# Last feed-forward of a four-layer block: earlier first products, half of the magnitudes in PSUM

**Profiler page.** One profiled execution on the slowest core, in us unless ns is written; L12 is line 12 of the kernel. 1 busy time (PEld: TensorE's weight loads), 2 busy tenths in 40 slices (PEclk: granted clock), 3 DMA queues, 4 the chain that ended last, 5 costly groups with the idle time before them and its releaser, 6 DMA issues.

```text
span 1058.5 us, 30008 instructions
## 1 busy us (share of the span) xinstructions
PE 891.5 (84%) x11463; PEld 693.8 (66%) x11481; DVE 874.2 (83%) x2299; ACT 679.1 (64%) x1740; POOL 579.1 (55%) x691
## 2 busy tenths in 40 slices
PE   8999999999999962699959999988889999634443
PEld 5888879988887841466638888844458777412222
DVE  5998988878899974256649999869979999799997
ACT  5888864368777730245437888868867788544553
POOL 6444402253457677222178888235653788667644
PEclk9999999999999976799979999969999999755565
DMA  8680000000000011465311111000000000000000
GB/s 219 130 308 3 2 2 2 2 2 2 3 17 28 27 39 51 127 181 155 104 37 35 32 33 33 7 1 1 2 2 3 2 2 3 1 5 16 15 21 25
DMA packets 60527, 44.43 MB, mean 42 GB/s; under 512 B 15196, under 2 KB 55781, under 8 KB 59366
## 3 DMA queue, kind: packets, MB, share of 16 engines
q1 hardware_dynamic: 55718, 34.09, 11.1%
q0 software_dynamic: 4096, 8.34, 2.8%
q10 hardware_dynamic: 576, 0.13, 0.1%
HBM read 23.73 MB, written 18.87 MB: 40 GB/s over the span
## 4 chain that ended last, share of the span: by engine, by line
PE 54%; DVE 19%; POOL 11%; issue 9%; ACT 3%; DMA 1%; DVEq 1%; POOLq 0%; SPq 0%; ACTq 0%
PE ps L777 9%; PE ps L735 8%; PE ps L708 6%; PE ps L618 4%; POOL big L1248 3%; PE ps L749 3%; PE ps L821 3%; PE ps L812 3%; PE ps L813 3%; PE ps L528 3%; DVE rowmax L1976 2%; POOL slots L1264 2%; PE ps L672 2%; PE ps L628 2%; DVE big L1848 2%
## 5 line engine op out<-in xcount | busy, mean ns | idle before, releaser
L1976 DVE TENSOR_REDUCE rowmax<-ps 128x16 f32<-128x1024 f32 x128 | 155.4, 1214 | 24.9 <-PE ps L708 23.8
L1982 DVE TENSOR_TENSOR sm<-ps,rowmax 128x512 f32<-128x512 f32 x256 | 164.9, 686 | 3.4
L1084 ACT ACTIVATE pr<-ps 128x512 f32<-128x512 f32 x256 | 139.0, 595 | 43.6 <-PE ps L777 39.0
L777 PE MATMUL ps<-cst,sm 128*128 128x128 f32 x1024 | 140.1, 277 | 12.2 <-DVE sm L1982 9.7
L735 PE MATMUL ps<-vbd,pr 128*64 128x18 f32 x4096 | 141.6, 212 | 0.6 <-ACT pr L1084 0.5
L735 PEld LDWEIGHTS ps<-vbd,pr 128*64 128x64 f32 x4096 | 133.9, 138 | 5.2 <-ACT pr L1084 1.6
L777 PEld LDWEIGHTS ps<-cst,sm 128*128 128x128 f32 x1024 | 112.1, 141 | 27.7 <-issue 19.0
L1407 POOL TENSOR_SCALAR xn<-x_sb,mv_all,rstd_all 128x128 f32<-128x128 f32 x122 | 97.5, 799 | 36.2 <-PE ps L672 29.0
L963 ACT ACTIVATE qbd<-ps,bqp,cst 128x128 f32<-128x128 f32 x256 | 104.9, 465 | 5.9 <-PE ps L688 2.1
L1248 POOL DMA_INDIRECT big<-expert_out,row_g x64 | 68.4, 1069 | 38.5 <-DMA expert_out<-xn_all 22.8
L1264 POOL DMA_INDIRECT slots<-xn_all,row_s x64 | 64.8, 1013 | 34.4 <-DVE sm L1982 18.2
(11 more groups left out here) (314 smaller groups left out, 2353.6 us busy)
## 6 DMA issues: line engine op xcount, KB each, us to landing
slots<-hT SPq DMA_DIRECT2D x8, 1024.0 KB, 12.0
sm<-slots SPq DMA_DIRECT2D x32, 256.0 KB, 3.2
expert_out<-xn_all SPq DMA_DIRECT2D x16, 256.0 KB, 3.0
ew<-in_L_ffn_w SPq DMA_DIRECT2D x24, 128.0 KB, 2.7
out<-x_sb SPq DMA_DIRECT2D x32, 64.0 KB, 1.5
slots<-xn_all,row_s POOLq DMA_INDIRECT x64
big<-expert_out,row_g POOLq DMA_INDIRECT x64, 2.7
x_sb<-in_x SPq DMA_DIRECT2D x1, 512.0 KB, 4.5
```

What stands on the lines that cost most here:

```text
L777: last = nc.tensor.transpose(turned[b][:, r * P:(r + 1) * P], sm[x][:, c:c + P], ident)
L1084: nc.scalar.activation(pr[y][:, b, :], turned[b], ACT.Exp, scale=SCALE).then_inc(p_ready[y], 1)
L1976: v.tensor_reduce(row3, sc, AX.X, ALU.max).then_inc(rowmax_ready[x], 1)
L1982: v.tensor_tensor(sm[x][:, :].rearrange("p (r g k) -> p r g k", r=RG, k=S)[:, part], sc[:, part], row3[:, part].unsqueeze(3).broadcast_to( ...
```

**Timings so far.**

| | value |
|---|---|
| time, median of 3 runs (lowest to highest) | 1060.05 us (1058.45 to 1060.27) |
| the profiled execution: its time, its span | 1060.33 us, 1058.5 us |
| busy share PE, DVE, ACT, POOL | 84%, 83%, 64%, 55% |
| mean granted TensorE clock | 0.901 |
| last scores of the attention subtracted (DVE L1982) | 907.10 to 908.39 us |
| silu table load in the drain (ACT L959) | 910.23, 1.28 us long |
| TensorE turns pair 0, idle before ended by DVE x_sb L1636 | 914.63 us |
| gate product of pair 14, of pair 15 (DVE L1820) | 1030.76, 1038.33 us |
| a scaling on GpSimd beside VectorE's last rounds (POOL L1278) | 1047.55, 1.93 us long |
| magnitudes in float32 on POOL (L1341, 128x512) | 1.50 us each |
| last residual (DVE L1858) | 1055.07 us |

**Task.**

```python
def fake_quant_nvfp4(x, global_scale):
    xb = x.reshape(sh[:-1] + (sh[-1] // BLOCK, BLOCK))
    amax = jnp.max(jnp.abs(xb), axis=-1, keepdims=True)
    sc = jnp.clip(amax / FP4_MAX * global_scale, 0.0, FP8_MAX)
    sc8 = sc.astype(jnp.float8_e4m3fn).astype(jnp.float32)
    dq = sc8 / global_scale
    ...
    a = jnp.clip(jnp.abs(xb) / safe_dq, 0.0, FP4_MAX)
    q = jnp.sign(xb) * _FP4_VALS[jnp.digitize(a, _FP4_MIDS)]
    return (q * dq).reshape(sh)
...
x = x + jnp.tanh(g_xattn[3]) * _L3_xattn_ref(_layernorm(x), ctx, ctx, ...)
gate_out = nvfp4_linear(x, gate_w, s_in[0])      # x: layernorm of the line above
up_out = nvfp4_linear(x, up_w, s_in[0])
hidden = jax.nn.silu(gate_out) * up_out
x = x + jnp.tanh(g_ffn[3]) * nvfp4_linear(hidden, down_w, s_in_down[0])
```

**Patch.** The first pair's transposes and products go from step T+2 to step T, its gates and its measuring to step T+1. The scratch of the block scales goes to the bank that holds the outputs, so that one bank is free for the magnitudes of each pair's first half; the second half's stay in SBUF. Lift and lowering are done half by half. The side magnitudes become bfloat16, and in the drain ScalarE computes them at the end of a step.

```diff
-FP4_WEIGHT_STEPS, MEASURE_STEPS, ROUND_STEPS = 16, 7, 3
+FP4_WEIGHT_STEPS, MEASURE_STEPS, ROUND_STEPS = 16, 7, 4
...
-        side_m = zero[:, 2 * SIDE * D:3 * SIDE * D]
+        side_m = zero[:, 2 * SIDE * D:5 * SIDE * D // 2].bitcast(BF16)
...
-        outputs = bank(1, 3)[:, P:(1 + NS) * P].rearrange("p (s d) -> p s d", s=NS)
-        fp4_ps = bank(1, 2)[:, 0:3 * (HW // Q16)].rearrange("p (n b) -> p n b", n=3)
+        outputs = bank(1, 3)[:, 0:NS * P].rearrange("p (s d) -> p s d", s=NS)
+        fp4_m = [bank(1, 2), late[:, 3 * HW:3 * HW + F2]]
+
+        def fp4_ps(g):
+            first = NS * P if g > 0 else 0
+            return bank(1, 3 if g > 0 else 2)[:, first:first + 3 * (HW // Q16)].rearrange("p (n b) -> p n b", n=3)
...  # TensorE, attention
+                    if l == 3 and t == T:
+                        pe.wait_ge(side_steps, side_count(0, SIDE_STEPS))
+                        turn_quantised(1, 0, side_q)
...
-                    if l == 3 and t == T + 2:
-                        pe.wait_ge(side_steps, SIDE_STEPS)
-                        turn_quantised(1, 0, side_q)
+                    if l == 3 and t == T:
                         lift_first(FFN3, (2, 3))
...  # TensorE, feed-forward
+                    if ph == 0:
+                        pe.wait_ge(quant_step[1], inverses_found(h))
...  # ScalarE
+                    if l == 3 and t == T + 1:
+                        gates3(0)
+                    if l == 3 and t < T and side_at(t, 7) is not None:
                         side_sizes_of(side_at(t, 7))
...
                     if l == 3 and t == T:
+                        empty_quantised(FFN3, 0)
                         load_table(ACT.Silu)
-                    if l == 3 and t == T + 2:
-                        empty_quantised(FFN3, 0)
-                        gates3(0)
                     if l == 3:
+                        if t >= T and side_at(t, 7) is not None:
+                            side_sizes_of(side_at(t, 7))
                         side_rows_of(t)
...  # VectorE
+                if done is not None:
+                    for s in range(NS):
+                        dve.wait_ge(y_ready[s], IT * FFN3 + done + 1)
                 link(v.tensor_reduce(top, blocks(src, Q16), AX.X, ALU.max, apply_absolute_value=True))
...
-                    link(v.scalar_tensor_tensor(r[:, part], m[:, part], 1.5 * 2.0 ** 22, r[:, part], ALU.max, ALU.add), n == 1)
-                if g > 0:
-                    dve.wait_ge(q_ready[1], g)
-                link(v.scalar_tensor_tensor(b, m, 1.5 * 2.0 ** 22, r, ALU.max, ALU.subtract))
+                    link(v.scalar_tensor_tensor(r[:, part], m[n], 1.5 * 2.0 ** 22, r[:, part], ALU.max, ALU.add))
+                    if g > 0 and n == 0:
+                        dve.wait_ge(q_ready[1], g)
+                    link(v.scalar_tensor_tensor(b[:, part], m[n], 1.5 * 2.0 ** 22, r[:, part], ALU.max, ALU.subtract))
                 v.tensor_scalar(b, b, 6.0, -6.0, ALU.min, ALU.max).then_inc(rounded, 1)
...
-                if h is not None:
-                    measure_group(h)
+                if h is not None and h > 0:
+                    measure_group(h, done)
...
+                if l == 3 and t == T + 1:
+                    measure_group(0, None)
```

More of the change, by code:

```diff
@@ L44, with side_count @@
 SIDE_LEAST, SIDE_DIVIDED, SIDE_LOWERED, SIDE_STEPS = 5, 6, 9, 11
+def side_count(m, n):
+    return SIDE_STEPS * m + n
 BATCHES = ((0, 8), (8, 16), (16, 22), (22, 27), (27, 32))
@@ L272, in flamingo @@
         fp4_in = [late[:, p * HW:(p + 1) * HW] for p in range(2)]
-        fp4_r, fp4_m = [late[:, 2 * HW:3 * HW], q_r[:, 0:HW]], late[:, 3 * HW:4 * HW]
+        fp4_r = [late[:, 2 * HW:3 * HW], q_r[:, 0:HW]]
         fp4_b = [late[:, 4 * HW:4 * HW + HW // 2].bitcast(BF16), q_b[:, 0:HW]]
@@ L901, in ffn3 @@
                 if px is not None:
-                    pe.wait_ge(side_steps, SIDE_STEPS * (px * NS // SIDE + 1))
+                    pe.wait_ge(side_steps, side_count(px * NS // SIDE, SIDE_STEPS))
                     turn_quantised(1, px * XW, side_q)
@@ L995, in side_rows_of @@
                         if m > 1:
-                            act.wait_ge(side_steps, SIDE_STEPS * (m - 2) + SIDE_LOWERED)
+                            act.wait_ge(side_steps, side_count(m - 2, SIDE_LOWERED))
                         for s in range(NS):
@@ L1003, in side_sizes_of @@
             def side_sizes_of(m):
-                act.wait_ge(side_steps, SIDE_STEPS * m + SIDE_DIVIDED)
+                act.wait_ge(side_steps, side_count(m, SIDE_DIVIDED))
                 nc.scalar.activation(side_m, side_x[m % 2], ACT.Abs, scale=2.0 ** 22).then_inc(side_sizes, 1)
@@ L1013, in magnitudes @@
                         act.wait_ge(quotients[1], 2 * g + n + 1)
-                    m = lifts[:, n, :] if last else fp4_m[:, part]
+                    m = lifts[:, n, :] if last else fp4_m[n]
                     nc.scalar.activation(m, fp4_r[last][:, part], ACT.Abs, scale=2.0 ** 22).then_inc(lifted, 1)
@@ L1068, in half @@
                         return
-                    if l == 3 and side_at(t, 7) is not None:
+                    if l == 3 and t == T + 1:
+                        gates3(0)
+                    if l == 3 and t < T and side_at(t, 7) is not None:
                         side_sizes_of(side_at(t, 7))
@@ L1317, in side_step @@
                 ins.then_inc(side_steps, 1)
-                pool.wait_ge(side_steps, SIDE_STEPS * m + n)
+                pool.wait_ge(side_steps, side_count(m, n))
             def side_deviations(m):
@@ L1809, in side_measured, with measure_group @@
                 if side_at(u, 6) is not None:
-                    dve.wait_ge(side_steps, SIDE_STEPS * side_at(u, 6) + SIDE_LEAST)
+                    dve.wait_ge(side_steps, side_count(side_at(u, 6), SIDE_LEAST))
                     v.reciprocal(side_s[:, 6, :], side_s[:, 5, :]).then_inc(side_tops, 1)
-            def measure_group(g):
+            def measure_group(g, done):
                 src = fp4_in[g % 2]
                 link = counted(quant_step[1], inverses_found(g) - MEASURE_STEPS)
-                top, magic, least = (fp4_ps[:, n, :] for n in range(3))
+                top, magic, least = (fp4_ps(g)[:, n, :] for n in range(3))
                 share, total, sc8, inv = (fp4_s[:, n, :] for n in (0, 1, 2 + g % 3, 5 + g % 2))
```

**Forecast.** The prediction took VectorE to bound the kernel in the last feed-forward, at 7.57 us a round without GpSimd's rounding. Its terms, 0 + 3 - 4 = -1 us, gave 1059.0 us, range 1055.5 to 1062.3.

**Effect.** Run time went up by 0.70%.

The changed kernel takes 1064.93 us (median of 11 runs, 1062.61 to 1073.46) against 1059.34 us before (11 runs, 1057.03 to 1060.50). The ratio is 1.0070, 95% interval 1.0045 to 1.0095: slower by 0.7%, some 5.6 us by the medians. Eight of the eleven runs lie between 1062.61 and 1065.65 us, three between 1071.42 and 1073.46. Two more executions on record, not among the eleven, took 1061.83 us (the profiled one) and 1070.65.

The account below looks back on a forecast made before the run.

Parts of the forecast that it names:

- the sum itself: Last feed-forward: start 0, four half operations +3 us, contention given back -4 us, together -1 us.
- The start: Start of the last feed-forward: the 4 us won on pair 0's gate product are given back before pair 1's, 0 gained.
- Four half operations in place of two halves and a whole: Lift and lowering in the last feed-forward's rounds: 0.2 us more in each of 15 rounds, 3 us lost.
- Contention with GpSimd given back: Lifts and lowering in the last feed-forward's rounds: of 8.9 us lost to GpSimd, an estimated 4 us come back.
- The other side: Feed-forward rounds: contention stays on SBUF halves, waiting for GpSimd's scaling opens gaps; only 1 us comes back, time 1062.5 us.

**Why the prediction was wrong.**

It forecast a gain of about 1 us on the 1060.05 us of the first three runs (1059.0, range up to 1062.3); the kernel takes 1064.93 us against 1059.34, slower by 0.7%.

The main cause of the slowdown is a hold-up of VectorE by GpSimd in the last attention. Every fourth tile VectorE adds a constant to four variances, 0.17 us of work on 128x4 elements in SBUF. At the same time GpSimd rounds the next inputs, which is called side work here. The bfloat16 magnitudes made one GpSimd operation of the side work 0.11 us shorter (1277 to 1168 ns), and the GpSimd subtraction that used to begin 0.08 us behind this addition now begins 0.02 us ahead of it; the addition then stands until the subtraction ends, up to 1.18 us. In the profiles 30 tiles of the last attention take 125.63 us instead of 119.89. Taking back the 16-bit magnitudes alone brought 1058.81 us; putting them alone into the kernel before brought 1064.21; keeping them and letting GpSimd do one tiny addition more, which moves the subtraction back behind VectorE's, brought 1057.44; and in the kernel before, with float32 magnitudes, three tiny VectorE additions put ahead of this one, so that one of them met the subtraction, brought 1066.36 against 1059.65 us. The Trainium skill, page "SBUF — State Buffer", section "SBUF: two separate sides", says that VectorE (in some forms) and GpSimd share a pair of ports which the one that starts first keeps for its whole instruction while the other fully blocks. By that rule the addition ends with the subtraction, and the trace agrees: 835.83 against 835.80 us.

A second part comes after the hold-up. TensorE, idle for 1.13 to 1.14 us, was then granted 1.2 GHz: for one slow tile (5.24 us) in the changed kernel's profile, for four tiles of 6.3 to 6.5 us in that of the kernel before with 16-bit magnitudes alone. In the changed kernel with one tiny GpSimd addition more, and in the changed kernel with float32 magnitudes, the granted clock stayed at 2.4 GHz from 785 to 909 us. The four slow tiles are 9.8 us longer than four tiles of 4 us, and that execution took 1074.72 us, 10.5 above the median of its kernel. That the changed kernel's own long runs (1071.42 to 1073.46 us) are of this kind is likely and was not traced; their mean granted clock is 0.891 to 0.900, against 0.901 to 0.909 in those below 1066 us.

Point by point:

- **The step that failed** was the sum itself: it had terms for the start of the feed-forward and for its rounds only, and put the last attention at nothing without a reason. The prediction mentioned 16-bit magnitudes as something that shortens GpSimd's part in two rounds of the feed-forward, and left out the last attention, where five more groups of four tiles are rounded beside a loop in which every engine runs in a fixed phase. The missing term measured +5.7 us in the profile, against 0.4 us that the 16-bit magnitudes won in the feed-forward. The rows for it were in the trace before: addition at 837.44, subtraction at 837.52, and in the drain the same addition, begun at 915.25 inside a GpSimd operation, held to 0.79 us.
- **The start, forecast 0:** right within 0.5 us, which were won. The forecast was that pair 0's gate product comes 4 us earlier, and that this is given back because its measuring stands ahead of the residual that TensorE waits for. It came 4.25 us earlier, counted from the attention's last subtraction, and from it to pair 1's product it took 8.31 us (916.98 to 925.29) against 8.66 forecast (the forecast's sum, 914.3 + 4.6 + 4.06, is 922.96 and not 922.9).
- **Four half operations in place of two halves and a whole, forecast +3 us:** too small. They cost 0.32 us a round, not 0.2, so 4.5 us in 14 rounds: the halves from SBUF begin 0.73 us apart, as those from PSUM do, not 0.66.
- **Contention with GpSimd given back, forecast 4 us:** also too small. From the gate product of pair 1 to that of pair 15, 14 rounds took 9.5 us more than 14 clean ones before (115.45 - 14 x 7.57) and 3.8 after (114.23 - 14 x 7.89): 5.7 us back, with the waits for the scaling already paid. The two errors cancel: -1.2 us where -1 was forecast, so this agreement is luck.
- **The other side, 1062.5 us** by contention that stays and waits for the scaling: the time went to that side and past it, but by another way. The waits were real, 3.1 us, and paid for. Its own terms (3 us lost, 1 won) give 1062.05, and the forecast range ended below 1062.5, at 1062.3.

**What to carry to other kernels.**

In a loop in which all engines are locked in phase, a change of one operation on an engine off the critical path, even a shorter one, moves starts against each other; look in the trace for pairs of VectorE and GpSimd operations that begin within a tenth of a us of each other before counting what a change "beside the path" costs. A tiny VectorE operation from SBUF to SBUF pays out of proportion: its price is what is left of the GpSimd operation that it meets (1.18 us in place of 0.17). Here a pause of 0.2 us on GpSimd, five times, was worth more than the time that the shorter operation saved; ordering the two engines by a semaphore might do the same and was not tried.

**What the runs showed of the hardware.**

- Making one input of GpSimd's two-input operations on 128x512 bfloat16 shortened them by some 9% (1277 to 1168 ns, 1278 to 1162), and making input and output of a maximum with a constant bfloat16 not at all (1496 to 1497 ns).
- VectorE's 128x4 addition, where it began inside one of GpSimd's side operations, ended 0.02 to 0.04 us after it: 835.83 after 835.80 in the changed kernel, 916.04 after 916.01 in the kernel before.
- Not every VectorE operation on SBUF is held. In the changed kernel the statistics of 128 values, begun at 839.06 us inside a GpSimd multiplication (838.87, 1.06 us long), took their usual 0.29 us, while the 128x4 addition, begun 0.02 us into the subtraction, took 1.18.
- After about the same idle time of TensorE the granted clock fell for one tile in the changed kernel (1.14 us idle before 838.15) and for about 27 us in the kernel before with 16-bit magnitudes alone (1.13 us before 841.75), and not at all at 856.41 us of the changed kernel (1.13 us).
